# Latent attention of an eight-core Trainium2 kernel: a list schedule with steps in pairs, additions per bank and all projections ahead, in place of a greedy order

## The chip, the cores and the metric

The program runs on all 8 cores of one Trainium2 chip. The metric is the device time of the slowest core in microseconds (us); lower is better. Cores 0 to 3 work on batch 0 and cores 4 to 7 on batch 1; the four cores of a batch share its tokens out. TensorE (PE) multiplies, VectorE (DVE) and ScalarE (ACT) read PSUM, GpSimd (POOL) works beside them, and SyncE (SP) issues most DMAs.

## The reference

The input is x, 2 x 2048 tokens of width 256. Four blocks follow each other, each with a residual: latent attention, a feed-forward part with weights and activations rounded to fp4, rotary attention, and the same feed-forward part. The change concerns the first block and the rounding of the feed-forward weights, which is done beside it:

```python
q = (x @ wq).reshape(Bq, Tq, N_KV, N_REP, HEAD_DIM)      # 8 heads of 128, 2 KV groups
k_lat = (x @ wk_down).reshape(Bq, Tq, N_KV, D_LAT)       # latent width 32
v_lat = (x @ wv_down).reshape(Bq, Tq, N_KV, D_LAT)
k = jnp.einsum('bkhl,ld->bkhd', k_lat, wk_up)
v = jnp.einsum('bkhl,ld->bkhd', v_lat, wv_up)
scores = jnp.einsum('bqhrd,bkhd->bhrqk', q, k) * scale   # causal mask, then softmax
probs = jax.nn.softmax(scores, axis=-1)
y = jnp.einsum('bhrqk,bkhd->bqhrd', probs, v)
return y.reshape(Bq, Tq, N_HEADS * HEAD_DIM) @ wo
```

## The kernel before

Every core computes the latent attention of all 2048 tokens of its batch; what follows (output projection, feed-forward, rotary attention, feed-forward) it does for its own 512 tokens, and from the first matmul of L1727 on both kernels run the same code.

**Units and steps.** The tokens are four chunks of 512. A unit is one chunk of queries for one group of 4 heads, so there are 8 units; unit u belongs to chunk u // 2. A unit of chunk c attends over 4(c+1) key tiles of 128; one key tile is a step. A step has 4 score banks (one per head, 128 keys x up to 512 queries): `scores` (L1065, with L1069 adding the causal mask on a diagonal tile) writes a bank into one of 3 PSUM score buffers, ACT takes the exponential (L1156) into one of 4 buffers of `latent_probs`, `values` (L1084) multiplies the four banks by the latent values and `sums` (L1102) multiplies them by ones for the softmax's denominator. These two use a quarter of the array's columns for each head, four matmuls of 32 columns side by side; the text calls such a stretch of matmuls a tiled run. Per matmul the trace has one or two records (f32 values and sums: two).

**Row maxima.** Before a unit's scores the kernel needs each query's largest score. It computes the scores a first time in `piece` matmuls (L1021, 16(c+1) per unit, 320 in all) into 3 further PSUM buffers (slots); DVE reads each one (L1350, or L1355 with the mask). After a unit's last piece DVE forms the row maxima, `turn` (L1029) transposes them, DVE splits them into two parts (L1371, L1374), and SP puts them in two more rows of the query stack (`load_max`, L915). Only then may the unit's scores start; the maximum is subtracted within the matmul.

**Projections and stacks.** For each chunk: norm statistics, `turn_x`, `query` (L992), `key` (L1002) and `value` (L1010) on PE, split into high and low parts on DVE. SP's `stack(c)` (L900) copies the query parts to the stack in 12 DMAs; POOL's queue copies the keys (L1199). Two chunks' queries fit, so `stack(2)` waits for the last score of unit 1, and `stack(3)` for that of unit 3.

**Closing a unit.** ACT keeps outputs and sums; SP gathers the sums (`gather` below, L922, 4 DMAs), DVE inverts them, SP spreads them again (L927, L932), and POOL divides (L1218). 

**Pairs.** For units 1 to 6 POOL adds the four banks of two steps (L1212, `add_pair`, 128x2048 in place in `latent_probs`), so that one `sums` does for two steps. Units 0 and 7 have a `sums` in every step.

**Weights.** `load_feed_forward` (L710, L711) loads 2.1 MB of feed-forward weights behind `stack(1)`. DVE rounds them in 12 parts (`quantize`, L747 to L755, L1393, L1394) and PE transposes them (L1037, L1048) when no piece is left.

**What sets the order.** `plan` (L125) walks through the steps and puts pieces, projections and closings between scores by estimated due times. Each engine then issues its part of that order; it is fixed when the program is built, and an engine waits at the head of its row for what is not ready.

## Time and profile before

| | us |
|---|---|
| median of 3 runs | 818.48 |
| lowest, highest run | 813.57, 819.02 |
| the profiled execution | 815.14 |
| its span (slowest core, core 1) | 813.3 |
| spans of the 8 cores | 802.6 to 813.3 |
| PE busy in the span | 727.9 (90%) |
| DVE busy | 603.2 (74%) |
| ACT busy | 349.3 (43%) |
| POOL busy | 225.7 (28%) |

The span is the stretch that the hardware profiler covers; the execution's time has 1.8 us more around it. Busy is the sum of an engine's instructions; the clock of PE (PEclk, 1.00 is 2.4 GHz and 0.50 is 1.2 GHz) is what was granted. The latent part ends at about 396 us of the span.

### The profile page before, as it was taken

Reading aid. Unit: us, or ns where it says so; the run is one execution under the profiler, and the core shown is the slowest. Engines: PE = TensorE matmul, PEld = TensorE weight load, DVE = VectorE, ACT = ScalarE, POOL = GpSimd, SP = SyncE. Lnnn points to the kernel's source line nnn. Section 1 sums busy time; section 2 is a strip of 40 time slices with the busy share of each in tenths; the row PEclk is TensorE's granted clock in tenths of the full one; section 3 lists DMA queues with packets and bytes.
Section 4 is the critical chain, followed back from the end, with each engine's and each line's share of the span. In section 5 each row is a group of like instructions: output and inputs, shape, how many; then the busy total and the mean of one; then the engine's idle time right before and its main releaser. Section 6 shows DMA issues by size and latency. Waiting matters only on the chain.

```text
span 813.3 us, 12013 instructions; the slowest of 8 cores (802.6 to 813.3 us)
## 1 busy us (share of the span) xinstructions
PE 727.9 (90%) x3890; PEld 394.6 (49%) x3890; DVE 603.2 (74%) x1468; ACT 349.3 (43%) x721; POOL 225.7 (28%) x181
## 2 busy tenths in 40 slices
PE   3998999999999999969988898999788999999764
PEld 3454444544444443323666677778432233344553
DVE  2684767878788889968499999997549999834523
ACT  0102415545455455636233354545441057677611
POOL 4210124555637367100232234233310000002010
PEclk9988959999999999989999999999867599999966
DMA  8470022013000000000030000000100000000000
GB/s 232 100 203 2 2 61 67 2 33 93 2 1 15 1 15 1 1 15 1 16 63 1 1 0 2 1 1 1 27 2 15 0 2 1 6 12 21 12 16 6
DMA packets 22295, 21.41 MB, mean 26 GB/s; under 512 B 8634, under 2 KB 16828, under 8 KB 22204
## 3 DMA queue, kind: packets, MB, share of 16 engines
q1 hardware_dynamic: 21468, 19.07, 9.2%
q0 software_dynamic: 768, 1.57, 0.8%
q8 instruction: 34, 0.56, 0.3%
q14 instruction: 25, 0.20, 0.1%
HBM read 11.29 MB, written 0.62 MB: 15 GB/s over the span
## 4 chain that ended last, share of the span: by engine, by line
PE 25%; DVE 11%; issue 8%; ACT 4%; POOL 2%; DMA 0%; SPq 0%; POOLq 0%; ACTq 0%; DVEq 0%
PE rotary_ps_slot L1672 5%; PE rotary_ps_out L1712 4%; PE rotary_ps_slot L1751 4%; PE rotary_ps_slot L1768 3%; PE rotary_ps_scores L1694 3%; ACT rotary_probs L1802 2%; DVE rotary_h_work L2112 2%; DVE rotary_h_source L2133 1%; DVE rotary_tile_shift L2088 1%; PE rotary_ps_slot L1731 1%; PE rotary_ps_slot L1626 1%; PE rotary_ps_slot L1760 1%; DVE rotary_h_work L2106 1%; DVE rotary_x_work L2114 1%; PE rotary_ps_slot L1638 1%
## 5 line engine op out<-in xcount | busy, mean ns | idle before, releaser
L1156 ACT ACTIVATE latent_probs<-latent_ps_scores 128x512 f32<-128x512 f32 (+3 forms) x320 | 152.5, 538 | 174.9 <-PE latent_ps_scores L1069 66.2
L1212 POOL TENSOR_TENSOR latent_probs<-latent_probs 128x2048 f32<-128x2048 f32 (+2 forms) x30 | 111.0, 3702 | 143.8 <-ACT latent_probs L1156 143.8
L1350 DVE TENSOR_REDUCE latent_piece_max<-latent_ps_slot 128x1 f32<-128x512 f32 x192 | 120.9, 683 | 20.5 <-PE latent_ps_slot L1021 19.7
L1021 PE MATMUL latent_ps_slot<-latent_k_stack,latent_q_stack 96*128 96x512 f32 (+3 forms) x320 | 120.1, 433 | 2.2 <-DVE latent_piece_max L1355 0.8
L1065 PE MATMUL latent_ps_scores<-latent_q_stack,latent_k_stack 98*128 98x512 f32 (+3 forms) x320 | 117.6, 418 | 4.3 <-DMA latent_q_stack<-latent_max_part 3.1
L1802 ACT ACTIVATE rotary_probs<-rotary_ps_scores 128x512 f32<-128x512 f32 (+3 forms) x160 | 72.2, 551 | 67.5 <-PE rotary_ps_scores L1694 54.3
L1021 PEld LDWEIGHTS latent_ps_slot<-latent_k_stack,latent_q_stack 96*128 96x128 f32 x320 | 58.7, 202 | 73.9 <-issue 70.8
L1065 PEld LDWEIGHTS latent_ps_scores<-latent_q_stack,latent_k_stack 98*128 98x128 f32 x320 | 62.3, 200 | 46.3 <-ACT latent_probs L1156 33.6
L1355 DVE CUSTOM_DVE_ANT_0 latent_ps_slot<-latent_ps_slot,future_q 128x128 f32<-128x128 f32 (+3 forms) x128 | 60.2, 515 | 25.3 <-PE latent_ps_slot L1021 25.2
L1084 PE MATMUL latent_ps_out<-latent_probs,latent_v_tiles 128*32 128x512 f32 (+3 forms) x640 | 76.7, 552 | 0.1
L1672 PE MATMUL rotary_ps_slot<-rotary_k_stack,rotary_q_stack 96*128 96x512 bf16 x160 | 66.0, 454 | 7.2 <-DVE rotary_piece_max L2035 3.7
L2035 DVE TENSOR_REDUCE rotary_piece_max<-rotary_ps_slot 128x1 f32<-128x512 f32 x96 | 58.1, 679 | 5.5 <-PE rotary_ps_slot L1672 5.4
L1768 PE MATMUL rotary_ps_slot<-w_down_T,rotary_hidden_T 128*128 128x256 f32 x240 | 59.5, 400 | 1.3 <-ACT rotary_hidden_T L1839 1.3
L1694 PE MATMUL rotary_ps_scores<-rotary_q_stack,rotary_k_stack 98*128 98x512 bf16 (+3 forms) x160 | 50.4, 362 | 3.2 <-ACT rotary_probs L1802 1.2
L1768 PEld LDWEIGHTS rotary_ps_slot<-w_down_T,rotary_hidden_T 128*128 128x128 f32 x240 | 48.0, 202 | 10.2 <-ACT rotary_hidden_T L1839 2.3
L1102 PE MATMUL latent_ps_sums<-latent_probs,ones 128*32 128x512 f32 (+3 forms) x400 | 50.3, 576 | 0.7 <-ACT latent_sums L1127 0.7
L1975 POOL TENSOR_TENSOR rotary_quantized<-rotary_h_work,rotary_h_scale 128x704 f32<-128x704 f32 x20 | 28.2, 1409 | 79.5 <-DVE rotary_h_work L2112 79.5
L1751 PE MATMUL rotary_ps_slot<-w_gate_up_T_high,rotary_x_high 128*128 128x512 f32 (+1 forms) x120 | 42.4, 436 | 6.0 <-DVE rotary_x_low L2122 2.1
L2037 DVE CUSTOM_DVE_ANT_0 rotary_ps_slot<-rotary_ps_slot,future_own 128x512 f32<-128x512 f32 x64 | 42.1, 724 | 2.3 <-PE rotary_ps_slot L1672 2.2
L2112 DVE SCALAR_TENSOR_TENSOR rotary_h_work<-rotary_h_bits,rotary_h_work 128x704 f32<-128x704 f32 x40 | 35.6, 890 | 7.0 <-ACT rotary_h_bits L1891 6.7
L1961 POOL TENSOR_TENSOR rotary_tile_rstd<-rotary_tile_variance_eps,minus_half 128x1 f32<-128x1 f32 x20 | 12.6, 631 | 99.2 <-DVE rotary_tile_variance_eps L2083 99.1
L1672 PEld LDWEIGHTS rotary_ps_slot<-rotary_k_stack,rotary_q_stack 96*128 96x128 bf16 x160 | 15.3, 102 | 49.8 <-issue 43.7
(187 smaller groups left out, 1092.4 us busy)
## 6 DMA issues: line engine op xcount, KB each, us to landing
latent_q_stack<-latent_q_part SPq DMA_DIRECT2D x48, 128.0 KB, 3.5
x_tok<-in_x SPq DMA_DIRECT2D x4, 512.0 KB, 9.2
latent_inverse<-latent_inverse SPq DMA_DIRECT2D x28, 64.0 KB, 2.0
latent_k_stack<-latent_k_part POOLq DMA_DIRECT2D x24, 64.0 KB, 3.3
raw_gu<-in_w_gu SPq DMA_DIRECT2D x1, 1408.0 KB, 9.9
latent_probs<-in_wqT_a SPq DMA_DIRECT2D x1, 1024.0 KB, 10.7
latent_probs<-in_wo_a SPq DMA_DIRECT2D x1, 1024.0 KB, 9.8
rotary_inverse<-rotary_inverse SPq DMA_DIRECT2D x16, 64.0 KB, 2.0
```

The lines of the kernel that those rows point to most:

```text
L1021: last = nc.tensor.matmul(out[:, 0:w], stacks.q[0:MROW, u % att.ring, row * P:(row + 1) * P], stacks.k[0:MROW, g % att.kv_groups, c * CH:c ...
L1065: last = nc.tensor.matmul(out[:, :, off:], stacks.k[:, g % att.kv_groups, n * P:(n + 1) * P], att.heads_of(stacks.q[:, u % att.ring, bank ...
L1084: last = nc.tensor.matmul(att.heads_of(ps_o[32 * h:32 * h + 32, :], off), stacks.v[:, n, vg:vg + 32], att.heads_of(probs[:, s % att.probs_ ...
L1156: nc.scalar.activation(att.heads_of(probs[:, s % att.probs_slots, bank], off), att.heads_of(ps_s[number % SCORE_BANKS][:], off), ACT.Exp, ...
L1212: nc.gpsimd.tensor_tensor(both, both, more, ALU.add).then_inc(pair_added, 1)
L1350: nc.vector.reduce_max(piece_max[:, u, row, c:c + 1], scored, AX_X).then_inc(slot_read, 1)
L1355: nc.vector.tensor_tensor_reduce(out=scored, in0=scored, in1=future[:, CH - w:CH], scale=1.0, scalar=3 * NEG, op0=ALU.add, op1=ALU.max, ac ...
L1672: nc.tensor.matmul(out[:, 0:w], stacks.q[0:MROW, own_chunk, row * P:(row + 1) * P], stacks.k[0:MROW, 0, c * CH:c * CH + w], start=True, st ...
L1694: last = nc.tensor.matmul(out[:, :, off:], stacks.k[:, 0, n * P:(n + 1) * P], att.heads_of(stacks.q[:, units[u][1], bank * CH:(bank + 1) * ...
L1751: last = nc.tensor.matmul(out[:, 0:hi - lo], part[:, c, :], w[:, c, lo:hi], start=n == 0 and c == 0, stop=n == 2 and c == DC - 1)
L1768: last = nc.tensor.matmul(out[:, 0:D], hidden_t[:, c, :], w_down[:, c, :], start=c == 0, stop=c == HB - 1)
L1802: nc.scalar.activation(att.heads_of(probs[:, s % att.probs_slots, bank], off), att.heads_of(ps_s[number % SCORE_BANKS][:], off), ACT.Exp, ...
```

## The change

The latent attention has a function of its own, `attend_latent`, and its order comes from `plan_latent`: jobs with durations and dependencies are put on the engines by a list scheduler (`Plan`, which the rotary part already used). What differs in the code:

- The four chunks are projected before the first score; before, the fourth projection and part of the third stood among unit 0's steps.
- Steps go in pairs. `values` (L1015) does both steps of a pair in one tiled run, and `sums` (L1038) stands right behind it. Tiled runs fall from 119 to 41.
- The addition of a pair is made bank by bank on POOL (L1203, 128x512, 144 of them) into new buffers `both` (2), for all units but 0 and 1. The part of a diagonal step that its partner lacks is summed directly (L1024). The columns of the sums matmuls fall from 90112 to 77824. Scores (320), pieces (320) and values (320) are as many as before.
- ACT takes over the normalization, the high halves of queries and keys, and the copies of the values from DVE; POOL takes the last multiplication of the weight rounding (L1213).
- SP loads the weights behind `stack` of the third chunk (`WEIGHTS_AFTER = 2`), and the order of SP's row is another (below). The rounding stands among the pieces of units 3 to 7, the transposes (L964, L975) ahead of unit 7's first score.

```diff
-PAIRED = range(1, 7)
+SUM_BUFFERS = 2
+WEIGHTS_AFTER = 2
...
-    def paired(self, u, n):
-        return self.sums_apart and u in PAIRED and (u < len(self.units) - 1 or n < self.units[u][1] * CHUNK_TILES)
+    def added(self, pair):
+        return self.units[self.steps[2 * pair][0]][1] > 0
...
-LATENT = Attention("latent", 8, 32, F32R, 2, [(0, 0), (1, 0), (0, 1)], 2, 32, 128 ** -0.5, T, 3, 4, 2, 120.0)
+LATENT_PLACES = (0, 1, 2, 3)
+LATENT = Attention("latent", 8, 32, F32R, 2, [(0, 0), (1, 0), (0, 1)], 2, 32, 128 ** -0.5, T, 3, 4, 2, LATENT_PLACES, ranks={"values": 6})
...
-def plan(att):
...
+def plan_latent(att):
...
+    for j, c in enumerate(att.chunk_order):
+        before = (j - att.buffers + 1) * att.groups - 1
+        p.job("stack", "SP", ("stack", c), 7200, [("from", "query", c, DC - 1)] + ([("scores", *steps[last_step[before]], last_row)] if before >= 0 else []), lands=3400)
+        if j == WEIGHTS_AFTER:
+            p.job("stack", "SP", ("load_weights",), 4500, lands=9000)
...
+    for n in range(parts):
+        for k in range(8):
+            p.job("round", "DVE", ("round", n, k), (450, 100, 220, 460, 200, 200, 460, 460)[k],
+                  [("round", n, k - 1) if k else ("load_weights",)] + (earlier("scale_w", n - 1) if k == 1 else []), port=k > 2)
+        p.job("scale_w", "POOL", ("scale_w", n), 900, [("round", n, 7)], port=True)
...
+    banks = [(*steps[s + i], bank) for s in range(0, len(steps), 2) for bank in range(GH) for i in range(2)]
...
+    urgency.update({"stack": 0, "round": 4, "turn_w_PE": 7, "turn_w_ACT": 7, "turn_w_DVE": 7, "scale_w": 1,
+                    "piece": 3, "read": 2, "sums": 3.9, "values": 4, "scores": 5, "exp": 2, "add": 0.5})
...
-def attend(nc, kept, att, raw, inputs, weights, stacks, probs, o_t):
...
+def attend_latent(nc, kept, att, raw, inputs, stacks, probs, o_t):
...
+                    if op[0] == "stack":
+                        c = op[1]
+                        place = att.chunk_order.index(c)
+                        first = place * att.groups % att.ring
+                        for m in range(DC):
+                            wait_freed(sp, ("query", c, m))
+                        if place >= att.buffers:
+                            u = (place - att.buffers + 1) * att.groups - 1
+                            sp.wait_ge(scores_ready, scored(*att.steps[2 * last_pair[u] + 1], GH - 1))
+                        for j, (qp, _) in enumerate(att.pairs):
+                            to = slice(32 * j, 32 * j + 32)
+                            for h in range(GH):
...
+                    elif op[0] == "gather":
+                        u = op[1]
+                        sp.wait_ge(sums_kept, u + 1)
+                        wait(sp, inverse_ready, u - 1)
...
-                def values(op):
-                    _, u, n = op
-                    g, c = units[u]
-                    off, _ = att.first(u, n)
-                    s = step_number[u, n]
-                    pe.wait_ge(probs_ready, GH * (s + 1))
-                    if n == 0:
-                        wait(pe, out_kept, u)
-                    vg = g % att.kv_groups * 32
-                    for h in range(GH):
-                        last = nc.tensor.matmul(att.heads_of(ps_o[32 * h:32 * h + 32, :], off), stacks.v[:, n, vg:vg + 32],
-                                                att.heads_of(probs[:, s % att.probs_slots, h], off), start=n == 0, stop=n == (c + 1) * tiles - 1)
-                    last.then_inc(probs_used, 1)
+                def values(op):
+                    pair = op[1]
+                    u = att.steps[2 * pair][0]
+                    g, c = units[u]
+                    end = (c + 1) * tiles - 1
+                    pe.wait_ge(probs_ready, 2 * GH * (pair + 1))
+                    if att.steps[2 * pair][1] == 0:
+                        wait(pe, out_kept, u)
+                        if pair not in added:
+                            wait(pe, sums_kept, u)
+                    vg = g % att.kv_groups * 32
+                    for s in (2 * pair, 2 * pair + 1):
+                        n = att.steps[s][1]
+                        off, _ = att.first(u, n)
+                        for h in range(GH):
+                            last = nc.tensor.matmul(ps_o[32 * h:32 * h + 32, off:], stacks.v[:, n, vg:vg + 32], probs[:, s % att.probs_slots, h, off:],
+                                                    start=n == 0, stop=n == end)
+                    for s in (2 * pair, 2 * pair + 1):
+                        n = att.steps[s][1]
+                        off, until = att.first(u, n)[0], CH
+                        if pair in added:
+                            until = att.first(u, att.steps[2 * pair + 1][1])[0] if s == 2 * pair else off
+                        if until > off:
+                            for h in range(GH):
+                                last = nc.tensor.matmul(ps_n[32 * h:32 * h + 32, off:until], kept["ones"][:], probs[:, s % att.probs_slots, h, off:until],
+                                                        start=n == 0, stop=n == end)
+                    last.then_inc(values_summed, 1)
-                def sums(op):
-                    _, u, n = op
-                    if att.paired(u, n):
-                        pe.wait_ge(pair_added, sum(other in sums_number and att.paired(*other) for other in att.steps[:step_number[u, n] + 1]))
-                        first = n - 1
-                    else:
-                        first = n
-                    off, _ = att.first(u, first)
-                    if first == 0:
-                        wait(pe, sums_kept, u)
-                    for h in range(GH):
-                        last = nc.tensor.matmul(ps_n[32 * h:32 * h + 32, off:CH], kept["ones"][:], probs[:, step_number[u, first] % att.probs_slots, h, off:CH],
-                                                start=first == 0, stop=n == (units[u][1] + 1) * tiles - 1)
-                    last.then_inc(sums_used, 1)
+                def sums(op):
+                    pair = op[1]
+                    u, n = att.steps[2 * pair + 1]
+                    off, _ = att.first(u, n)
+                    pe.wait_ge(pair_added, GH * sums_at(pair))
+                    if n == 1:
+                        wait(pe, sums_kept, u)
+                    for h in range(GH):
+                        last = nc.tensor.matmul(ps_n[32 * h:32 * h + 32, off:], kept["ones"][:], both[:, added.index(pair) % SUM_BUFFERS, h, off:],
+                                                start=n == 1, stop=n == (units[u][1] + 1) * tiles - 1)
+                    last.then_inc(sums_made, 1)
...
+                def normalize(c):
+                    act.wait_ge(have_shift, c + 1)
+                    if c >= 1:
+                        wait_filled(act, ("turn_x", c - 1, DC - 1))
+                    for t in range(tiles):
+                        last = nc.scalar.activation(xn[:, t, :], x[:, c * tiles + t, :], ACT.Identity, bias=shift[:, c % 2, t:t + 1],
+                                                    scale=rstd[:, c % 2, t:t + 1])
...
-                def add_pair(u, n):
-                    s, (off, _) = step_number[u, n], att.first(u, n)
-                    pool.wait_ge(probs_ready, GH * (s + 1))
-                    pool.wait_ge(probs_used, s)
-                    both, more = probs[:, (s - 1) % att.probs_slots, :, off:], probs[:, s % att.probs_slots, :, off:]
-                    added[0] += 1
-                    nc.gpsimd.tensor_tensor(both, both, more, ALU.add).then_inc(pair_added, 1)
-                    pool.wait_ge(pair_added, added[0])
...
+                    elif op[0] == "add":
+                        _, pair, bank = op
+                        u, n = att.steps[2 * pair + 1]
+                        off, _ = att.first(u, n)
+                        a = added.index(pair)
+                        pool.wait_ge(probs_ready, scored(u, n, bank))
+                        if a >= SUM_BUFFERS and bank == 0:
+                            pool.wait_ge(sums_made, a - SUM_BUFFERS + 1)
+                        nc.gpsimd.tensor_tensor(both[:, a % SUM_BUFFERS, bank, off:], probs[:, 2 * pair % att.probs_slots, bank, off:],
...
+                    elif op[0] == "scale_w":
+                        n = op[1]
+                        pool.wait_ge(round_step, 8 * n + 8)
+                        nc.gpsimd.tensor_tensor(by_block(weight_parts[n]), by_block(work[:]), spread_blocks(scale[:]), ALU.mult).then_inc(rounded, 1)
```

On SP, around the third chunk's stack. Before; L900 is `stack`, L915 `load_max`, L922 `gather`, L927 and L932 `spread`, L710 and L711 the weights:

```order
L900 DMA latent_q_stack<-latent_q_part 32x2x512 x24
L710 DMA raw_gu<-in_w_gu 128x11x256
L711 DMA raw_down<-in_w_down 128x2x704
L915 DMA latent_q_stack<-latent_max_part 1x16x128 x4
L922 DMA latent_sums_sq<-latent_sums 32x1x16 x4
L915 DMA latent_q_stack<-latent_max_part 1x16x128 x2
L927 DMA latent_inverse<-latent_inverse_sq 128x16
L932 DMA latent_inverse<-latent_inverse 32x512 x4
L900 DMA latent_q_stack<-latent_q_part 32x2x512 x12
```

After; L849 is `stack`, L858 `load_max`, L866 `gather`, L871 and L876 `spread`, L701 and L702 the weights:

```order
L858 DMA latent_q_stack<-latent_max_part 1x16x128 x4
L866 DMA latent_sums_sq<-latent_sums 32x1x16 x4
L871 DMA latent_inverse<-latent_inverse_sq 128x16
L876 DMA latent_inverse_all<-latent_inverse 32x512 x4
L849 DMA latent_q_stack<-w_gate_up_T_high 32x2x512 x4
L849 DMA latent_q_stack<-w_gate_up_T_low 32x2x512 x4
L849 DMA latent_q_stack<-w_gate_up_T_high 32x2x512 x4
L701 DMA raw_gu<-in_w_gu 128x11x256
L702 DMA raw_down<-in_w_down 128x2x704
L866 DMA latent_sums_sq<-latent_sums 32x1x16 x4
L858 DMA latent_q_stack<-latent_max_part 1x16x128 x2
```

The two DMAs of unit 2's `load_max` stood ahead of the third chunk's 12 stack DMAs; now they stand behind these, behind both weight loads and behind the gather of unit 1. At the fourth chunk it is the same: `load_max` of unit 4 stood ahead of the stack, and is now behind it and behind unit 3's gather.

On PE, at the end of unit 1, where unit 2's maxima are closed. Before; L1021 is a piece, L1029 the `turn` of unit 2, L1065 and L1069 a score:

```order
L1021 MATMUL latent_ps_slot<-latent_k_stack,latent_q_stack 128x384 x3
L1021 MATMUL latent_ps_slot<-latent_k_stack,latent_q_stack 128x512 x8
L1029 MATMUL latent_ps_slot<-ident,latent_row_max 16x128
L1065 MATMUL latent_ps_scores<-latent_q_stack,latent_k_stack 128x128
L1069 MATMUL latent_ps_scores<-future_k,ident 128x128
L1021 MATMUL latent_ps_slot<-latent_k_stack,latent_q_stack 128x512 x2
L1065 MATMUL latent_ps_scores<-latent_q_stack,latent_k_stack 128x128
L1069 MATMUL latent_ps_scores<-future_k,ident 128x128
```

After; L949 is a piece, L956 the `turn` of unit 2, L991 a score (the first row of it is unit 2's first), L1015 values and L1024 sums of unit 1:

```order
L1015 MATMUL latent_ps_out<-latent_probs,latent_v_tiles 32x256 x4
L1015 MATMUL latent_ps_out<-latent_probs,latent_v_tiles 32x128 x4
L1024 MATMUL latent_ps_sums<-latent_probs,ones 32x256 x4
L1024 MATMUL latent_ps_sums<-latent_probs,ones 32x128 x4
L949 MATMUL latent_ps_slot<-latent_k_stack,latent_q_stack 128x512 x8
L956 MATMUL latent_ps_slot<-ident,latent_row_max 16x128
L949 MATMUL latent_ps_slot<-latent_k_stack,latent_q_stack 128x512 x4
L949 MATMUL latent_ps_slot<-latent_k_stack,latent_q_stack 128x128 x4
L949 MATMUL latent_ps_slot<-latent_k_stack,latent_q_stack 128x512 x4
L949 MATMUL latent_ps_slot<-latent_k_stack,latent_q_stack 128x256 x4
L949 MATMUL latent_ps_slot<-latent_k_stack,latent_q_stack 128x512 x3
L991 MATMUL latent_ps_scores<-latent_q_stack,latent_k_stack 128x512
```

Before, unit 2's `turn` stood ahead of four score banks of unit 1 (the last three rows show the first two). Now all of unit 1 stands ahead of it, and between it and unit 2's first score there are 19 pieces of unit 3 and nothing else.

On PE, in unit 7, the last one. Before; L1037 is a transpose of weights, L1065 a score, L1084 values, L1102 sums:

```order
L1037 MATMUL latent_ps_slot<-ident,raw_gu 128x128 x3
L1065 MATMUL latent_ps_scores<-latent_q_stack,latent_k_stack 128x512 x3
L1084 MATMUL latent_ps_out<-latent_probs,latent_v_tiles 32x512 x4
L1065 MATMUL latent_ps_scores<-latent_q_stack,latent_k_stack 128x512
L1102 MATMUL latent_ps_sums<-latent_probs,ones 32x512 x4
```

After; L964 and L975 are transposes of weights, L991 a score, L1015 values, L1038 sums:

```order
L964 MATMUL latent_ps_slot<-ident,raw_gu 128x128 x3
L975 MATMUL latent_ps_slot<-ident,raw_down 128x128 x10
L975 MATMUL latent_ps_slot<-ident,raw_down 64x128 x2
L991 MATMUL latent_ps_scores<-latent_q_stack,latent_k_stack 128x512 x11
L1015 MATMUL latent_ps_out<-latent_probs,latent_v_tiles 32x512 x8
L1038 MATMUL latent_ps_sums<-latent_both,ones 32x512 x4
L991 MATMUL latent_ps_scores<-latent_q_stack,latent_k_stack 128x512 x8
```

A pair of steps had four tiled runs with scores between them; it has one now, and the transposes stand ahead of the unit.

## Rows read from the trace of the kernel before

**Rows 1.** Busy time by stage, core 1 (columns named in the first line).

```profile
core 1: us, PE busy (x) PEld busy (x) DVE busy (x) ACT busy (x) POOL busy (x), PEclk, DMA share, GB/s
...
100.00:126.00 26.00, 23.90 (x91) 12.12 (x83) 17.04 (x48) 5.92 (x15) 7.66 (x9) 0.61 0.36 83
126.00:331.00 205.00, 203.88 (x1213) 94.21 (x1212) 173.22 (x362) 107.51 (x228) 115.70 (x39) 1.00 0.08 18
...
353.00:396.00 43.00, 42.54 (x295) 16.80 (x293) 25.04 (x54) 22.69 (x47) 1.28 (x1) 0.95 0.03 7
```

**Rows 2.** Timeline of PE, 63 to 80 us (start us, us, instruction, count).

```profile
63.93 0.79 PE L1065 MATMUL latent_ps_scores<-latent_q_stack,latent_k_stack 98*128 98x512 f32 x1 [3.14 <-DMA latent_q_stack<-latent_max_part]
...
68.62 4.69 PE L992 MATMUL latent_ps_slot<-latent_out,w_q_absorbed 128*128 128x512 f32 x8
...
76.91 0.36 PE L1021 MATMUL latent_ps_slot<-latent_k_stack,latent_q_stack 96*128 96x256 f32 x1
```

**Rows 3.** Timeline of PE, 98 to 115 us.

```profile
101.79 5.85 PE L1021 MATMUL latent_ps_slot<-latent_k_stack,latent_q_stack 96*128 96x384 f32 x10 [0.28 <-DVE latent_piece_max L1350]
...
113.80 0.78 PE L1065 MATMUL latent_ps_scores<-latent_q_stack,latent_k_stack 98*128 98x512 f32 x1
```

**Rows 4.** Timeline of SP's queue, 25 to 130 us (start us, us over all of a row).

```profile
48.70 0.58 SPq L710 DMA_DIRECT2D raw_gu<-in_w_gu  x1
...
95.53 2.41 SPq L922 DMA_DIRECT2D latent_sums_sq<-latent_sums  x4
110.20 1.15 SPq L915 DMA_DIRECT2D latent_q_stack<-latent_max_part  x2
...
114.94 9.68 SPq L900 DMA_DIRECT2D latent_q_stack<-latent_q_part  x12
```

**Rows 5.** DMA issues, 0 to 60 us (KB each, median us from issue to landing).

```profile
raw_down<-in_w_down SPq DMA_DIRECT2D x1, 704.0 KB, 11.0
...
raw_v_up<-in_wv_upT SPq DMA_DIRECT2D x1, 16.0 KB, 7.6
```

**Rows 6.** DMA issues, 105 to 145 us.

```profile
latent_q_stack<-latent_max_part SPq DMA_DIRECT2D x4, 8.0 KB, 1.8
```

**Rows 7.** Timeline of PE, 250 to 258 us.

```profile
252.52 1.07 PE L1102 MATMUL latent_ps_sums<-latent_probs,ones 128*32 128x512 f32 x8
253.41 1.04 PE L1084 MATMUL latent_ps_out<-latent_probs,latent_v_tiles 128*32 128x512 f32 x8
...
256.66 1.06 PE L1084 MATMUL latent_ps_out<-latent_probs,latent_v_tiles 128*32 128x512 f32 x8
257.65 0.74 PE L1021 MATMUL latent_ps_slot<-latent_k_stack,latent_q_stack 96*128 96x512 f32 x2
```

**Rows 8.** Timeline of PE in unit 7, two windows of 329 to 360 us.

```profile
331.10 1.97 PE L1065 MATMUL latent_ps_scores<-latent_q_stack,latent_k_stack 98*128 98x512 f32 x4 [0.56 <-ACT latent_probs L1156]
...
339.25 1.07 PE L1102 MATMUL latent_ps_sums<-latent_probs,ones 128*32 128x512 f32 x8
...
342.57 1.06 PE L1102 MATMUL latent_ps_sums<-latent_probs,ones 128*32 128x512 f32 x8
...
352.56 1.12 PE L1037 MATMUL latent_ps_slot<-ident,raw_gu 128*128 128x128 f32 x4 [7.04 <-DVE raw_gu L1394]
...
356.93 0.85 PE L1037 MATMUL latent_ps_slot<-ident,raw_gu 128*128 128x128 f32 x4
357.53 0.47 PE L1065 MATMUL latent_ps_scores<-latent_q_stack,latent_k_stack 98*128 98x512 f32 x1
```

**Rows 9.** Timeline of ACT in unit 7.

```profile
340.78 1.57 ACT L1156 ACTIVATE latent_probs<-latent_ps_scores 128x512 f32<-128x512 f32 x3 [0.83 <-PE latent_ps_scores L1065]
```

**Rows 10.** Timeline of POOL and DVE, 323 to 331 us.

```profile
324.28 3.45 POOL L1212 TENSOR_TENSOR latent_probs<-latent_probs 128x1536 f32<-128x1536 f32 x1 [1.48 <-ACT latent_probs L1156]
324.33 3.44 DVE L748 TENSOR_SCALAR latent_quant_scale<-latent_quant_peak 128x22 f32<-128x22 f32 x1
```

**Rows 11.** Group of POOL, shapes apart (count, busy us, mean ns).

```profile
L1212 POOL TENSOR_TENSOR latent_probs<-latent_probs 128x512 f32<-128x512 f32 x6 | 7.7, 1277 | 9.7 <-ACT latent_probs L1156 9.6
```

901 lines of the change are left out of this document (402 added, 499 removed).

## Prediction

> **What bounds the kernel now.** I read the busy time by stage first, then the timeline of PE around each boundary of it, then SP's queue, and last what DVE and POOL do where they run together. By stage, PE is busy 203.88 of 205 us from 126 to 331, at a clock of 1.00 [rows 1]: the middle of the latent part is PE-bound, with DVE close behind at 173.22. The losses lie at its two ends. From 100 to 126 the clock is 0.61, a mix of its two levels of 1.2 and 2.4 GHz [rows 1]; ahead of it, from 101.79, PE is held by DVE, which takes 5.85 us for ten pieces [rows 3]. In unit 7 PE waits 7.04 us for the rounded weights [rows 8], and that unit runs from 331.10 to about 395. What follows (from L1727 on) is the same code in both kernels, so the sum is over three stretches: start to the first score of unit 2 (113.80 now [rows 3]), from there to the first score of unit 7 (331.10 [rows 8]), and unit 7 (about 64.0 us).
>
> **1. Start to unit 2's first score: +9.7 us.** The third chunk's projection stands now between 68.62 and 76.91, behind unit 0's first score at 63.93 [rows 2]; it moves ahead of that score, as does the rest of the projections that stood there. That is 8.3 us, of which I take 0.5 off for copies that go to ACT: first score of unit 0 at 71.7. From there to unit 1's last score, now 63.93 to 113.60, 49.7 us, there go the 8.3 us of projection, 7.7 us of ten DVE-gated pieces that then come after unit 1 (5.85 us and 0.28 us ahead of them [rows 3], and I take 1.6 more for the row maximum behind them), about 3.5 us for 13 further pieces that move too, at 0.27 each (an estimate from the two of 0.74 us with overlapping ends [rows 7]), and 1.5 us for 8 tiled runs fewer (12 to 4, at the price of part 2). So unit 1 ends at 71.7 + 28.8 = 100.5.
>
> Behind it stands SP's queue. Its stack of the third chunk waits for unit 1's last score, and `load_max` of unit 2, which stood ahead of it at 110.20, is now behind the 12 stack DMAs (9.68 us), the two weight loads (0.58 and as much again, some 1.4), and the gather (2.41) [rows 4]. The transfer itself then takes its 1.15 us of issue and 1.8 us of landing [rows 4, 6], with 0.5 us off for what overlaps: 100.5 + 9.7 + 1.4 + 2.4 + 2.5 = 116.5, or 2.7 later than now. PE has 28 pieces in that time, gated by DVE at 0.585 us each [rows 3], 16 us, which just hides it. But 2.1 MB of weights are under way in the same queue. At the start of the kernel a 16 KB load behind large ones took 7.6 us to land, and the 704 KB load 11.0 us [rows 5], against 1.8 us for the maxima when the queue is clear [rows 6]. If the maxima land with the weights, it is 111.6 (weights issued) + 11 + some, about 123.5. The ends are +2.7 and +11; I take +9.7, since the 16 KB load is the nearest row.
>
> A rule of the Trainium skill ("DMA: Bandwidth & Descriptors", section "Queues, rings and completion order") speaks of this: descriptors in one ring are consumed in order, though completion isn't first in, first out by issuing engine. By its first half the small load waits for what was queued before it; by its second it could land early. The 7.6 us of the 16 KB load agree with the first half, and no row shows a small load that passed a big one.
>
> **2. Unit 2's first score to unit 7's: +12.5 us** on 217.3.
> - Tiled runs: units 2 to 6 have 77 now and 28 after, and nearly as many columns. Eight records take 0.89 us to the next start where another tiled run follows and 0.99 where another matmul follows [rows 7], so leaving costs 0.10; entering I take at as much (no row parts it). 49 x 0.20 = -9.8 (range -5 to -12).
> - The nine groups of weight transposes come in from unit 7: 0.60 us each (356.93 to 357.53 [rows 8]) is 5.4, and 2.1 more where the last four stand in a row and wait for their readers: +7.5.
> - Now PE is at the low clock until about 126 [rows 1], 12 us behind unit 2's first score, in which half the work is lost; that start falls away: -6.
> - The last 29 us of unit 6 now have no pieces between the scores, and the scores wait for exponentials of 0.52 us [rows 9]; pieces of unit 7 fill this: -3 (0 to -6).
> - Fourth chunk: its stack waits for unit 3's last score. `load_max` of unit 4, now ahead of it, comes behind 9.68 + 2.41 us [rows 4] and lands 14.3 us after that score. PE has 12 pieces of unit 5 for that, about 7.5 us: hole of +6.8.
> - Unit 6: its `turn` comes behind ten pieces and three transposes, and only six pieces (3.5 us) cover the split on DVE, 1.15 of issue and 1.8 of landing [rows 4, 6], behind a `spread` on SP: +4 (0 to 8).
> - Clock behind the holes. The one row of such a stretch shows 0.61 over 26 us [rows 1] after a stretch of short waits on DVE. Three holes (units 2, 4, 6) may each bring some us of it: +7 (0 to 14).
> - POOL and DVE. Where an addition of POOL (3.45 us) begins 0.05 us ahead of an instruction of the rounding on DVE, that one takes 3.44 us [rows 10], and DVE stands. Now this happens in unit 6 alone, where DVE has time. After, the rounding stands among the pieces, and DVE is already at 173 of 205 us [rows 1], with the 12 roundings (some 39 us) coming in against copies going out to ACT. The additions are shorter, 1.28 us for a bank [rows 11]. At 12 x 7 instructions the most is 12 x 7 x 1.28 = 107 us of DVE's time, of which a few per cent meet PE: +4 (0 to 16).
> - Unit 6's last values and sums stood behind unit 7's first scores and are now ahead: +2.
>
> Sum: -9.8 + 7.5 - 6 - 3 + 6.8 + 4 + 7 + 4 + 2 = +12.5.
>
> The Trainium skill ("SBUF — State Buffer", section "SBUF: two separate sides") calls the port pair that DVE and GpSimd share an exclusive lock, held for the whole instruction. The 3.44 us row agrees. By that rule every addition holds DVE's two-input instructions as long as it runs itself, which stands against this change, as it puts the rounding where DVE has least time; it is rival B.
>
> **3. Unit 7: -15.4 us.** The wait of 7.04 us goes, since the weights are rounded before [rows 8]. The nine transposes go, 5.4 us. A step without piece takes 3.32 us (339.25 to 342.57 [rows 8]), a pair 6.64. After, a pair has 16 records of values (0.85 + 0.99), 8 of sums (0.99) and 8 scores behind one another. With three banks free, the run of 2.8 us hides three exponentials of the eight (8 x 0.52 = 4.2 [rows 9]); then ACT waits for PE's next score, about 1.9 us: 6.1 a pair. Six full pairs give 6 x 0.5 = 3.0. The diagonal ones are taken as now. That makes -15.4 (range -12 to -18). Low clock at its start, 0.95 mean over 353 to 396 [rows 1], isn't counted.
>
> **Sum.** 9.7 + 12.5 - 15.4 = +6.8 on the profiled execution's 815.14: 821.9. That execution lies 3.3 us under the median of 818.48, within the runs shown (813.57 to 819.02). I say 822. A measurement of this kernel tells about 1% (8 us) from no change; 822 is 0.4% over the median, so this is no change.
>
> **Rivals.**
> - A, faster: the holes are covered. The maxima land 1.8 us after their issue although weights are under way (7 us less in part 1), the clock stays up behind short holes (7 less), the rounding meets few additions (4 less), and part of the hole of unit 4 is filled as its pieces run slower on DVE than I take them (3 less). That is 822 - 21 = 801. For it: part 3 and the tiled runs (-25 together) are read from rows and hardly fail. Against it: SP's order is fixed, and the stack's 9.7 us stand ahead of the maxima twice.
> - B, slower: DVE becomes the bound in units 3 to 6. The place is the rounding among pieces, the price 1.28 us for each of its instructions that meets an addition [rows 11]. DVE has 205 - 173 = 32 us free; a rounding of 39 us uses that up except for what goes to ACT (about 20 us). It decides once more than some ten collisions stand in a unit: at 40% of 84 instructions, 0.4 x 84 x 0.64 (half an addition each) = 21 us of DVE, with 16 of them on PE: 822 + 12 = 834 and up to 838.
> - C, the same time by another way: what part 1 loses is given back, because unit 3's 19 pieces are done in the hole and not later. I counted these as work that leaves the stretch after; if it is worth more (19 x 0.27 = 5 us), 817.
>
> **How the numbers follow.** Forecast with C: 0.40 (within 1%: 810.3 to 826.7, nearly all). A: 0.31. B, or all holes with a low clock behind each: 0.29. Range 798 to 838: from A's 801 less 3 for the tiled runs' upper price, to B's end. Faster by over 1% 0.31, within 1% 0.38, slower by over 1% 0.31 (0.02 of the forecast's chance lie above the bound).
>
> **What would show it.** In the timeline of PE: unit 0's first score at 71 to 73, unit 1's last at about 100, unit 2's first at 123 (at 116 to 117 the maxima landed early), idle time there released by the DMA of the maxima; 6 to 8 us of the same ahead of unit 4; unit 7 in 47 to 51 us without a wait on DVE. In the groups of DVE: the rounding's two-input instructions (L752, L1393 of before) at 0.6 to 0.8 us mean; over 1.3 is rival B, and then PE's idle time in units 3 to 6 is released by DVE's reads of pieces. The prediction is wrong if unit 2's first score is before 112, if unit 7 takes over 55 us, or if DVE is idle under 5% from unit 3 to 6.

## The result, and the profile after

| | before | after |
|---|---|---|
| median of 4 runs, us | 816.09 (813.57 to 819.02) | 824.35 (821.70 to 827.81) |
| ratio, 95% interval | | 1.0104 (1.0068 to 1.0140) |
| profiled execution, us | 815.14 | 827.81 |
| span of the slowest core, us | 813.3 (core 1) | 826.0 (core 2) |
| mean span of the 8 cores, us | 808.9 | 819.1 |
| first matmul of the part behind (L1727, now L1644), slowest core | 396.98 | 404.44 |
| the same, mean of 8 cores | 395.6 | 400.2 |
| from there to the span's end, mean of 8 cores | 413.3 | 418.9 |

Ratios, and the mean spans in the table of the experiments, leave out executions in a slower state, in which the cores of one die ran longer at a lower granted clock or the whole lay over 1.5% above the fastest; medians are of all.

The changed kernel is about 1% slower. The forecast was 822 us and "no change", with 798 to 838 as the range. The last three rows already say that the loss has two halves: some 4.6 us in the latent part, and 5.6 us in a part whose code didn't change. The means are worked out from each core's span and the first row of that matmul in its timeline.

The busy times of the page, after:

```profile
PE 734.4 (89%) x3938; PEld 416.6 (50%) x3938; DVE 569.2 (69%) x1416; ACT 368.6 (45%) x763; POOL 279.2 (34%) x307
```

DVE gave work away (603.2 before) and POOL took work on (225.7). PE is 6.5 us busier, though the latent part has no more matmuls than before and fewer columns of sums. The clock fits that: its mean over the span is 0.888 on core 2 here and was 0.916 on core 1 before, and matmuls take longer at the lower clock.

Busy time by stage, core 2 of the changed kernel:

```profile
core 2: us, PE busy (x) PEld busy (x) DVE busy (x) ACT busy (x) POOL busy (x), PEclk, DMA share, GB/s
...
110.00:125.00 15.00, 10.86 (x23) 6.36 (x24) 10.54 (x33) 0.08 (x1) 0.00 (x0) 0.52 0.68 179
...
180.00:196.00 16.00, 12.07 (x58) 7.02 (x58) 14.28 (x41) 2.44 (x5) 1.24 (x3) 0.68 0.49 110
...
240.00:286.00 46.00, 43.06 (x279) 22.34 (x278) 42.28 (x94) 21.70 (x46) 26.92 (x26) 0.99 0.04 8
286.00:296.00 10.00, 8.95 (x24) 5.63 (x23) 9.20 (x19) 4.04 (x8) 3.95 (x4) 0.55 0.11 30
296.00:350.00 54.00, 53.13 (x356) 27.10 (x355) 43.64 (x91) 30.82 (x66) 35.81 (x33) 1.00 0.01 2
350.00:404.00 54.00, 50.48 (x292) 19.92 (x292) 0.32 (x2) 32.14 (x69) 36.79 (x33) 0.91 0.02 6
```

There are three stretches at a clock of 0.52 to 0.68, at 110, 180 and 286 us. These are the holes ahead of units 2, 4 and 6. The first lies about where the kernel before had its own (0.61 from 100 to 126 [rows 1]); the other two are new and fall where PE was busy 203.88 of 205 us before. In unit 7 DVE has next to nothing left to do (0.32 us).

The hole ahead of unit 2, in PE's timeline (the answer to [rows 3]):

```profile
110.65 0.61 PE L956 MATMUL latent_ps_slot<-ident,latent_row_max 128*16 128x128 f32 x2 [1.61 <-DVE latent_row_max L1276]
...
123.69 0.76 PE L949 MATMUL latent_ps_slot<-latent_k_stack,latent_q_stack 96*128 96x512 f32 x1 [3.08 <-DVE latent_piece_max L1267]
124.25 0.63 PE L991 MATMUL latent_ps_scores<-latent_q_stack,latent_k_stack 98*128 98x512 f32 x1
```

SP's queue there (the answer to [rows 4]):

```profile
108.53 2.52 SPq L849 DMA_DIRECT2D latent_q_stack<-w_gate_up_T_high  x4
111.09 0.59 SPq L701 DMA_DIRECT2D raw_gu<-in_w_gu  x1
111.72 0.80 SPq L702 DMA_DIRECT2D raw_down<-in_w_down  x1
112.56 2.74 SPq L866 DMA_DIRECT2D latent_sums_sq<-latent_sums  x4
115.34 1.32 SPq L858 DMA_DIRECT2D latent_q_stack<-latent_max_part  x2
```

and how long the small loads took, 105 to 150 us (KB each, median us from issue to landing; the answer to [rows 6]):

```profile
latent_sums_sq<-latent_sums SPq DMA_DIRECT2D x4, 2.0 KB, 8.4
latent_q_stack<-latent_max_part SPq DMA_DIRECT2D x4, 8.0 KB, 4.5
```

The 2 KB gather of unit 1's sums, queued behind 2.1 MB of weights, took 8.4 us. The 4.5 us of the maxima are a median over two units: unit 2's two transfers, behind the weights, took 7.1 and 7.3 us, unit 3's at 139 us, when the queue is clear, 1.8 and 1.9. PE's row names DVE as what it waited for; DVE's own timeline says what DVE waited for:

```profile
122.91 0.25 DVE L1294 RECIPROCAL latent_inverse_sq<-latent_sums_sq 128x16 f32<-128x16 f32 x1 [3.21 <-DMA latent_sums_sq<-latent_sums]
```

The inversion of the sums stands in DVE's row among the reads of unit 3's pieces. While it waited for its 2 KB, pieces were not read, slots not freed, and PE stood. This is a wait handed on: DMA to DVE to PE.

Unit 7, PE's timeline (the answer to [rows 8]):

```profile
350.49 0.94 PE L991 MATMUL latent_ps_scores<-latent_q_stack,latent_k_stack 98*128 98x512 f32 x3
351.95 4.21 PE L991 MATMUL latent_ps_scores<-latent_q_stack,latent_k_stack 98*128 98x512 f32 x8 [0.52 <-ACT latent_probs L1131]
...
364.19 1.92 PE L1015 MATMUL latent_ps_out<-latent_probs,latent_v_tiles 128*32 128x512 f32 x16
366.05 0.73 PE L991 MATMUL latent_ps_scores<-latent_q_stack,latent_k_stack 98*128 98x512 f32 x2
...
370.47 1.92 PE L1015 MATMUL latent_ps_out<-latent_probs,latent_v_tiles 128*32 128x512 f32 x16
372.21 1.04 PE L1038 MATMUL latent_ps_sums<-latent_both,ones 128*32 128x512 f32 x8
...
376.76 3.60 PE L1015 MATMUL latent_ps_out<-latent_probs,latent_v_tiles 128*32 128x512 f32 x16
```

A pair takes 6.28 and 6.29 us at the full clock (364.19 to 370.47 to 376.76), against 6.64 before. The run at 376.76 takes 3.60 us for the same 16 records, and so does the first one of the unit (356.10, 3.64 us): the clock fell twice inside unit 7.

The kernel before, at the start of its unit 7 on core 1; the first row is unit 6's last score and the second unit 7's first three:

```profile
328.06 0.33 PE L1065 MATMUL latent_ps_scores<-latent_q_stack,latent_k_stack 98*128 98x128 f32 x1
...
328.27 1.05 PE L1065 MATMUL latent_ps_scores<-latent_q_stack,latent_k_stack 98*128 98x512 f32 x3
...
331.10 1.97 PE L1065 MATMUL latent_ps_scores<-latent_q_stack,latent_k_stack 98*128 98x512 f32 x4 [0.56 <-ACT latent_probs L1156]
```

Unit 7 began at 328.27 us and not at 331.10, where [rows 8] and the prediction put its first score; 331.10 is its fourth. With this mark the stages compare as follows (first scores of units 2 and 7, first matmul of the part behind):

| stage | slowest cores, before, after, us | mean of 8 cores, before, after, us | forecast |
|---|---|---|---|
| start to unit 2 | 113.80, 124.25 (+10.5) | 115.1, 123.2 (+8.1) | +9.7 |
| unit 2 to unit 7 | 214.5, 226.2 (+11.8) | 212.2, 224.0 (+11.8) | +12.5 |
| unit 7 | 68.7, 53.95 (-14.8) | 68.4, 52.9 (-15.4) | -15.4 |
| the part behind | 416.3, 421.6 (+5.2) | 413.3, 418.9 (+5.6) | 0 |

### The profile page after: what moved, and what is told of

The parts are those of the page before. It is cut to its first block, busy times and chain, and to the rows that moved or that the text cites. A ratio compares the mean times of both kernels' runs of the same rounds, so it can differ in the third digit from the quotient of the medians.

```text
span 826.0 us, 12917 instructions; the slowest of 8 cores (813.1 to 826.0 us)
## 1 busy us (share of the span) xinstructions
PE 734.4 (89%) x3938; PEld 416.6 (50%) x3938; DVE 569.2 (69%) x1416; ACT 368.6 (45%) x763; POOL 279.2 (34%) x307
## 4 chain that ended last, share of the span: by engine, by line
PE 25%; DVE 10%; issue 8%; ACT 4%; POOL 2%; DMA 1%; SPq 0%; POOLq 0%; ACTq 0%; DVEq 0%
PE rotary_ps_slot L1589 5%; PE rotary_ps_slot L1668 4%; PE rotary_ps_slot L1685 4%; PE rotary_ps_out L1629 3%; PE rotary_ps_scores L1611 3%; ACT rotary_probs L1719 2%; DVE rotary_h_work L2029 2%; DVE rotary_h_source L2050 1%; DVE rotary_tile_shift L2005 1%; PE rotary_ps_slot L1555 1%; PE rotary_ps_slot L1543 1%; PE rotary_ps_slot L1648 1%; PE rotary_ps_slot L1644 1%; PE rotary_ps_slot L1677 1%; DVE rotary_h_work L2023 1%
## 5 line engine op out<-in xcount | busy, mean ns | idle before, releaser
L1131 ACT ACTIVATE latent_probs<-latent_ps_scores 128x512 f32<-128x512 f32 (+1 forms) x320 | 148.6, 545 | 162.7 <-PE latent_ps_scores L991 95.0
L1203 POOL TENSOR_TENSOR latent_both<-latent_probs 128x512 f32<-128x512 f32 (+2 forms) x144 | 155.6, 1106 | 104.0 <-ACT latent_probs L1131 103.2
L949 PE MATMUL latent_ps_slot<-latent_k_stack,latent_q_stack 96*128 96x512 f32 (+3 forms) x320 | 131.3, 464 | 13.4 <-DVE latent_piece_max L1267 5.4
L991 PE MATMUL latent_ps_scores<-latent_q_stack,latent_k_stack 98*128 98x512 f32 (+1 forms) x320 | 120.6, 424 | 2.2 <-ACT latent_probs L1131 1.9
L949 PEld LDWEIGHTS latent_ps_slot<-latent_k_stack,latent_q_stack 96*128 96x128 f32 x320 | 65.1, 214 | 67.7 <-issue 61.2
L991 PEld LDWEIGHTS latent_ps_scores<-latent_q_stack,latent_k_stack 98*128 98x128 f32 x320 | 65.2, 206 | 28.6 <-ACT latent_probs L1131 17.2
L1015 PE MATMUL latent_ps_out<-latent_probs,latent_v_tiles 128*32 128x512 f32 (+3 forms) x640 | 73.1, 578 | 0.4 <-ACT latent_probs L1131 0.4
L1987 DVE TENSOR_TENSOR x_tok<-x_tok,rotary_ps_slot 128x256 f32<-128x256 f32 x16 | 6.6, 415 | 55.5 <-PE rotary_ps_slot L1644 55.5
```

The source lines that it names most:

```text
L949: nc.tensor.matmul(free_slot(op)[:, 0:w], stacks.q[0:MROW, u % att.ring, row * P:(row + 1) * P], stacks.k[0:MROW, g % att.kv_groups, c * C ...
L991: last = nc.tensor.matmul(out[:, off:], stacks.k[:, g % att.kv_groups, n * P:(n + 1) * P], stacks.q[:, u % att.ring, bank * CH + off:(bank ...
L1015: last = nc.tensor.matmul(ps_o[32 * h:32 * h + 32, off:], stacks.v[:, n, vg:vg + 32], probs[:, s % att.probs_slots, h, off:], start=n == 0 ...
L1131: nc.scalar.activation(probs[:, s % att.probs_slots, bank, off:], ps_s[number % SCORE_BANKS][:, off:], ACT.Exp, scale=att.scale).then_inc( ...
L1203: nc.gpsimd.tensor_tensor(both[:, a % SUM_BUFFERS, bank, off:], probs[:, 2 * pair % att.probs_slots, bank, off:], probs[:, (2 * pair + 1) ...
```

## The experiments

Each ratio is to runs of the kernel before on the same chip, whose median was 815.45 us beside e1, e2, e5 and e7, 818.30 beside e3, e4, e6 and e8, and 819.21 beside e9 to e12. "Mean span" is the mean over the eight cores' spans and all executions of the run that count; the kernel before had 807.7, 807.8 and 809.1 us on these three chips. "Latent end" is the start of L1644's (or L1727's) first matmul, "part behind" the span less that, both as means of the eight cores of one profiled execution; "unit 2" is the first score of unit 2, the same mean (123.2 in the profile after, 124.2 in its repeat).

| run | median us | ratio (95%) | mean span | unit 2 | latent end | part behind |
|---|---|---|---|---|---|---|
| before | 816.09 | | 807.7 to 809.1 | 115.1 | 395.6 | 413.3 |
| after | 824.35 | 1.0104 (1.0068 to 1.0140) | 818.0 | 123.2 | 400.2 | 418.9 |
| e8 after again | 824.54 | 1.0102 (1.0073 to 1.0130) | 817.8 | 124.2 | 399.4 | 419.0 |
| e1 weights early | 824.14 | 1.0086 (1.0055 to 1.0118) | 816.2 | 119.9 | 397.2 | 418.1 |
| e2 maxima first | 824.38 | 1.0105 (1.0050 to 1.0161) | 819.4 | 124.8 | 401.1 | 418.1 |
| e3 no rounding | 819.05 | 1.0032 (0.9997 to 1.0068) | 813.2 | 123.7 | 395.2 | 417.3 |
| e4 no additions | 818.45 | 1.0031 (1.0008 to 1.0053) | 812.8 | 123.1 | 393.9 | 417.9 |
| e5 fill | 820.76 | 1.0066 (1.0031 to 1.0102) | 814.5 | 124.1 | 399.6 | 415.8 |
| e6 split runs (one run) | 827.66 | | 821.9 | 123.1 | 400.9 | 420.9 |
| e7 before, weights late | 825.93 | 1.0104 (1.0064 to 1.0144) | 814.9 | 114.4 | 400.7 | 411.8 |
| e9 places 0, 1, 3, 2 | 823.86 | 1.0045 (0.9996 to 1.0095) | 811.5 | 125.5 | 392.0 | 419.8 |
| e10 before, pairs in unit 7 | 824.20 | 1.0095 (1.0067 to 1.0124) | 818.6 | 115.4 | 405.4 | 413.9 |
| e11 before, fill in unit 7 | 815.86 | 0.9983 (0.9964 to 1.0002) | 811.1 | 113.1 | 391.7 | 418.3 |
| e12 early and fill | 821.49 | 1.0065 (1.0034 to 1.0097) | 814.8 | 123.3 | 400.3 | 413.5 |

**e8, the changed kernel again.** No edit.

> The changed kernel again, beside the others on one chip. Both theories: ratio 1.007 to 1.014, unit 2's first score at 123 to 125 on the slower cores, unit 7 in 50 to 53 us.

1.0102 came out, and unit 2's first score at 121.8 to 126.3 by core: the 1% is there a second time, the spread of this mark over the cores is 4.5 us and more than I had given it. Unit 7 takes 52.3 us on the mean (52.9 in the first profile).

**e1 and e2: what stands behind the weights.** e1:

```diff
+                sp_order = [op for op in order if op != ("load_weights",)]
+                sp_order.insert(sp_order.index(("stack", 1)) + 1, ("load_weights",))
-                for op in order:
+                for op in sp_order:
```

> Edit: the changed kernel with its two weight loads moved on SP's row alone, from behind the third chunk's stack to behind the second's; every other row as it is. Theory: in the hole ahead of unit 2 the gathered sums (8.4 us to land) and the maxima wait behind 2.1 MB of weights, DVE's inversion holds the pieces, and PE is idle 3.08 us there. Then the 2 KB gather lands in about 2 us, the idle time goes, unit 2's first score comes at 120 to 121 in place of 124.2, and the whole is 3 to 5 us shorter (ratio to before about 1.005). Rival 1: the 12 stack DMAs ahead hold it all the same, or the 19 pieces at DVE's pace do: unit 2's first score stays within 1 us, ratio 1.010. Rival 2: the clock hangs on the idle time, then it rises earlier and over 6 us come back.

e2 has the same two lines for `("load_max", 2)`, put ahead of `("load_weights",)`.

> Edit: the changed kernel with unit 2's maxima on SP's row ahead of the weight loads; the gather of unit 1's sums stays behind them. Theory (what held PE was DVE's inversion, which waits for the gather, and not the maxima): the maxima land in about 2 us, but PE still idles some 3 us behind DVE, and unit 2's first score stays at 123 to 125; ratio as the changed kernel's 1.010. Rival (my prediction's wording, the maxima are what is late): unit 2's first score at 120 or 121 and 3 us less.

DVE's group of inversions from 105 to 130 us, e1 first, then e2:

```profile
L1296 DVE RECIPROCAL latent_inverse_sq<-latent_sums_sq 128x16 f32<-128x16 f32 x1 | 0.2, 249 | 0.0
```

```profile
L1296 DVE RECIPROCAL latent_inverse_sq<-latent_sums_sq 128x16 f32<-128x16 f32 x1 | 0.3, 253 | 6.5 <-DMA latent_sums_sq<-latent_sums 6.5
```

In e1 the gather landed in 1.7 us and the wait is gone; unit 2 starts 3.3 to 4.3 us earlier and the latent part ends 2.2 to 3.0 us earlier. The total's interval overlaps with that of no gain (1.0055 to 1.0118), so in time the gain is not shown, in the trace it is. With the queue clear unit 2 starts at 119.9 and not at the 116.5 of the prediction's sum: from unit 1's last score PE has the 28 pieces at DVE's pace and the `turn` between them, some 18.5 us where the prediction had 16 for the pieces. In e2 the maxima landed in 1.8 us, and it helped nothing: the gather went one place back in the queue, DVE waited 4.6 us on the mean of the cores (6.5 on the slowest) where it had waited 3.2 and 3.8 in the two profiles of the changed kernel, and unit 2 started no earlier. So it was the gather and not the maxima.

**e7: the late weights alone, in the kernel before.**

```diff
-                        if op[1] == 1:
+                        if op[1] == 2:
                             inputs.load_feed_forward(sp)
```

> Edit: the kernel before with its weight loads behind the third chunk's stack, as the change has them; unit 2's maxima stay ahead of that stack. Theory: the late load costs only what stands behind it in SP's row; here that is the gather of unit 1's sums, whose inversion on DVE stands among unit 3's pieces, so at most 3 to 5 us are lost around 125 to 135 and perhaps a lower clock; ratio 1.000 to 1.006. Rival: a bulk load disturbs that stretch wherever the small loads stand: ratio 1.008 or more.

This one line costs as much as the whole change: 1.0104, where I expected 1.006 at the most; the size is the rival's. The mechanism is the expected one. DVE's timeline at unit 3's pieces, core 6:

```profile
142.77 0.25 DVE L1416 RECIPROCAL latent_inverse_sq<-latent_sums_sq 128x16 f32<-128x16 f32 x1 [4.90 <-DMA latent_sums_sq<-latent_sums]
```

The kernel before waits 0.0 us at this instruction on every core. What the wait brings with it shows in the cores beside each other, windows of core 4 (which waits 0.0 us here too) and core 6 of this run, then core 6 of the kernel before:

```profile
130.00:150.00 20.00, 20.00 (x131) 9.93 (x130) 16.84 (x41) 8.11 (x20) 10.60 (x4) 1.00 0.11 31
130.00:150.00 20.00, 15.33 (x81) 6.96 (x77) 11.55 (x30) 8.45 (x16) 7.59 (x2) 0.83 0.48 135
```

```profile
130.00:150.00 20.00, 20.00 (x129) 10.31 (x126) 16.28 (x44) 10.14 (x24) 11.06 (x4) 1.00 0.06 17
```

The six cores that wait 2.8 us or more have a clock of 0.67 to 0.83 in these 20 us; the two that wait 0.0 and 0.5 us have 1.00, as all eight cores of the kernel before, though the same weights are under way. So it is the wait, and the low clock with it, and not the bulk load as such: the rival's reason is not borne out, and my 3 to 5 us had no size for what the clock costs. The latent end is 5.1 us later on the mean, and 9.2 us on the latest core (407.94 against 398.70). The mean span of the four runs is 7.2 us above that of the kernel before, so the 1% is a loss on the cores in general and not only on the slowest. With e1 this says that the late load is a true loss of the change, but not that taking it away gives 1% back: in e1 the 19 pieces at DVE's pace still stand there.

**e3 and e4: the rounding and the additions.** e3:

```diff
-                    elif op[0] == "round":
-                        round_part(op)
...
-                        nc.gpsimd.tensor_tensor(by_block(weight_parts[n]), by_block(work[:]), spread_blocks(scale[:]), ALU.mult).then_inc(rounded, 1)
...
-                    pe.wait_ge(rounded, GU_PARTS)
+                    pe.wait_ge(raw.ffn_loaded, 32)
```

e4:

```diff
-                        nc.gpsimd.tensor_tensor(both[:, a % SUM_BUFFERS, bank, off:], probs[:, 2 * pair % att.probs_slots, bank, off:],
-                                                probs[:, (2 * pair + 1) % att.probs_slots, bank, off:], ALU.add).then_inc(pair_added, 1)
...
-                        last = nc.tensor.matmul(ps_n[32 * h:32 * h + 32, off:], kept["ones"][:], both[:, added.index(pair) % SUM_BUFFERS, h, off:],
+                        last = nc.tensor.matmul(ps_n[32 * h:32 * h + 32, off:], kept["ones"][:], probs[:, (2 * pair + 1) % att.probs_slots, h, off:],
...
-                            act.wait_ge(pair_added, GH * added.index(before) + bank + 1)
+                            act.wait_ge(sums_made, sums_at(before))
```

> Edit: the changed kernel without the rounding of the feed-forward weights (the 96 instructions on DVE and the 12 on POOL are left out, so the weights stay as loaded); order else unchanged. Theory: among the pieces of units 3 to 6 the rounding costs what my term of +4 says, since DVE is busy 92% from 240 to 286 and PE idles 13 us in all ahead of pieces: the time from unit 2's first score to unit 7's falls by 4 to 8 us of 226. Rival B (DVE is the bound there): it falls by 12 us or more. Rival: rounding lies in DVE's free time and under 2 us come back.

> Edit: the changed kernel without POOL's 144 additions; a pair's sums matmul reads the second step's exponentials alone, so the denominators lack half their terms. Theory: additions cost through the rounding's two-input instructions only; L1321 on DVE, now 0.80 us mean, falls to 0.53, which frees some 9 to 12 us of DVE's time, and PE gets 1 to 3 us back. Unit 7 doesn't change by over 1 us. Rival: PE waits for the additions (L1038 behind L1203), then unit 7 and others get 5 us or more back.

From unit 2's to unit 7's first score the mean of the cores is 224.0 and 222.8 us in the two profiles of the changed kernel, 218.3 in e3 and 219.4 in e4: 5.1 and 4.0 us come back. In time both show: their ratios of 1.0032 and 1.0031 lie apart from the 1.0102 of the changed kernel on the same chip, as do the mean spans, 813.2 and 812.8 against 817.8. The rounding's groups on DVE of the changed kernel, 125 to 350 us, core 2:

```profile
L1321 DVE TENSOR_TENSOR latent_round_work<-latent_round_work,latent_round_bits 128x352 f32<-128x352 f32 x24 | 19.3, 802 | 0.4
L1315 DVE TENSOR_TENSOR latent_round_work<-raw_gu,latent_round_quotient 128x352 f32<-128x352 f32 x8 | 8.2, 1021 | 0.1
```

The same two in e4, without additions (L1309 and L1303 there):

```profile
L1309 DVE TENSOR_TENSOR latent_round_work<-latent_round_work,latent_round_bits 128x352 f32<-128x352 f32 x24 | 12.5, 519 | 0.4
L1303 DVE TENSOR_TENSOR latent_round_work<-raw_gu,latent_round_quotient 128x352 f32<-128x352 f32 x8 | 4.2, 519 | 0.1
```

Alone such an instruction takes 0.525 us in the kernel before, too (L1393, 337 to 352 us). Without additions even the one-input L1319 fell, from 423 to 343 ns, and the scale's 128x22 instruction (L1311) from 545 to 172. All of the rounding on DVE in this window takes 57 us with the additions and 39 without: they slow it by half again. The reverse hardly holds: an addition of 128x512 takes 1.30 us on the mean beside the rounding and 1.28 in e3 without it. The Trainium skill, "SBUF — State Buffer", section "SBUF: two separate sides", calls the port pair of the two engines an exclusive lock; DVE's side of it agrees, and on POOL's side these means show next to no waiting. What comes back in PE's time is 4 to 5 us in this stretch. That is an upper bound for the collisions: e3 takes away the whole rounding, and e4 also what else the additions hold. The theory of e4 had 1 to 3 us of PE's time and got 4.0; unit 7 gave 1 to 1.5 us (51.5 against 52.9 and 52.3), not the rival's 5. Rival B's 12 us are not there.

**e6: the price of a boundary.** In unit 7 a matmul of 128 columns behind each step's values:

```diff
+                        if u == len(units) - 1:
+                            nc.tensor.matmul(slots[0][:, 0:P], kept["ident16"][:], kept["future_k"][:], start=True, stop=True)
```

> Edit: the changed kernel with one small matmul of 128 columns (nothing reads it) behind each step's values in unit 7: 16 of them. Each pair's tiled run is cut in two. Theory: leaving a tiled run costs 0.10 us and entering one as much; with the matmul's own 0.06 to 0.1 that is 0.3 us for the cut in a pair, 8 cuts and 8 matmuls more at places where a run would go on with sums: 16 x 0.28, unit 7 longer by 4 to 5 us unless the exponentials on ACT hide it. Rival: a boundary costs nothing, and unit 7 is longer by under 1.5 us.

PE's timeline in unit 7, core 5:

```profile
362.05 1.06 PE L1019 MATMUL latent_ps_out<-latent_probs,latent_v_tiles 128*32 128x512 f32 x8
363.04 0.23 PE L1022 MATMUL latent_ps_slot<-future_k,ident 128*128 128x128 bf16 x1
363.20 1.06 PE L1019 MATMUL latent_ps_out<-latent_probs,latent_v_tiles 128*32 128x512 f32 x8
364.20 0.23 PE L1022 MATMUL latent_ps_slot<-future_k,ident 128*128 128x128 bf16 x1
```

Eight records take 0.99 and 1.00 us ahead of a small matmul and that matmul 0.16, together 2.15 for the two steps; in the changed kernel the same 16 records take 1.86 to the next score (364.19 to 366.05). So the cut costs 0.29 with the matmul in it, and leaving and entering together some 0.2 by estimate, with 0.06 to 0.1 taken off for the matmul itself, as I took it. But unit 7 got only 1.7 to 2.3 us longer (54.6 against 52.9 and 52.3 on the mean), where I expected 4 to 5, and is nearer to the rival's 1.5: the 16 cuts are paid at under half their price, I think because PE waits for ACT between the runs anyway (0.22 us and slow scores behind it), which no run here parts. It is one execution.

**e5 and e12: the clock in the hole.** Behind each of the 19 pieces ahead of unit 2's first score, two matmuls of 512 columns:

```diff
+                    if last_score < n < first_score and op[0] == "piece":
+                        wait(pe, probs_ready, free_bank - SCORE_BANKS + 1)
+                        for _ in range(2):
+                            nc.tensor.matmul(ps_s[free_bank % SCORE_BANKS][:], stacks.k[0:MROW, 0, 0:P], stacks.k[0:MROW, 0, 0:CH], start=True, stop=True)
```

> Edit: the changed kernel with two more matmuls of 512 columns, into a free score buffer, behind each of the 19 pieces between unit 1's last score and unit 2's first (work that no output needs). Theory: the granted clock of about 0.50 from 110 to 125 comes from PE's idle stretches between pieces that wait for DVE; filled, the clock stays at 1.00 there and in the first us of unit 2, and unit 2 to the end loses 3 to 6 us less. The pieces themselves are at DVE's pace, so unit 2's first score moves by under 1 us. Rival: the clock in this stretch doesn't hang on those gaps: it stays near 0.5, the added 38 matmuls take 0.43 us each, 16 us, and the time is up to 10 us longer.

The edit's condition also takes in the nine pieces between unit 1's last score and the `turn`, 28 in all. Windows of e5's core 4:

```profile
110.00:125.00 15.00, 13.46 (x63) 10.42 (x62) 11.28 (x34) 0.00 (x0) 0.00 (x0) 1.00 0.68 180
```

The clock went from 0.52 to 1.00 in the same stretch, so it does hang on PE's short gaps there. And yet unit 2 starts and the latent part ends where they did (124.1; 399.6 against 399.4 and 400.2): these pieces go at DVE's pace at either clock. The total's interval (1.0066, 1.0031 to 1.0102) overlaps with that of no gain, but the mean span of its nine runs is 3.4 us below the changed kernel's (814.5 against 818.0 and 817.8), and in the profile some 3 us are found in the part behind, 415.8 against 418.9. My theory was right on the clock and wrong on where it pays.

e12 has e1's and e5's edits together.

> Edit: the changed kernel with both the early weight loads on SP's row and the filling matmuls between the 19 pieces ahead of unit 2. Theory: the two act on different things, the idle time behind DVE's inversion (3 us) and the clock (4 us), so they add: ratio 1.002 to 1.005, latent part ending at 395 to 397 on the mean of the cores. Rival: they give back the same us: ratio as with the filling alone, 1.0066.

1.0065, as the filling alone: the rival. Unit 2 starts at 123.3 and not at 119.9, and the early weights give nothing. I think that PE's 56 added matmuls set the start then; no run parts that.

**e10: pairs in unit 7, in the kernel before.**

```diff
-PAIRED = range(1, 7)
+PAIRED = range(1, 8)
```

> Edit: the kernel before with its additions of pairs on POOL for unit 7 too (12 of its 16 steps): one part of the change alone. Theory: unit 7 loses 6 tiled runs of sums at 0.99 us, 6 us; but each addition takes 4.59 us on POOL and stands against the rounding on DVE, for which PE waits 7.04 us at the unit's start; with 6 additions across it that wait grows by up to 4 us. Sum -2 to -6, ratio 0.993 to 0.998. Rival: the wait for the rounded weights takes all of it: ratio 1.000 to 1.005.

Slower, 1.0095, where theory and rival had at most 1.005. PE's wait for the rounded weights, which was 7.04 us [rows 8], and DVE's rounding behind it, core 2, 325 to 365 us:

```profile
363.56 1.12 PE L1037 MATMUL latent_ps_slot<-ident,raw_gu 128*128 128x128 f32 x4 [15.06 <-DVE raw_gu L1394]
```

```profile
L1393 DVE TENSOR_TENSOR latent_q_part<-latent_q_part 128x352 f32<-128x352 f32 x7 | 7.9, 1132 | 0.2
L1394 DVE TENSOR_TENSOR raw_gu<-latent_q_part,latent_quant_scale 128x352 f32<-128x352 f32 x7 | 7.9, 1131 | 0.2
```

I had given the additions up to 4 us of extra wait; they cost 8.0. A second wait of 3.5 us for the weights of `raw_down` comes later in the unit (L1048, none before), and the clock over the whole unit is 0.88 on core 2 against 0.93; together they outweigh the six tiled runs that go, and unit 7 takes 77.7 us on the mean in place of 68.4. Pairing more steps without moving the rounding away first is a loss. That is the side of the change that its own order gets right.

**e11: does the rest period in unit 7 matter later?** In the kernel before, 24 matmuls of 512 columns where PE waits for the weights:

```diff
+                    if op[1] == 0:
+                        for _ in range(24):
+                            nc.tensor.matmul(free_slot(op)[:], stacks.k[0:MROW, 0, 0:P], stacks.k[0:MROW, 0, 0:CH], start=True, stop=True)
```

> Edit: the kernel before with 24 matmuls of 512 columns ahead of the first weight transpose of unit 7, where PE waits 7.04 us for DVE (about 5.4 us of work that no output needs, into the slot that the transpose then overwrites). It asks why the part behind the latent one, the same code, takes 413.3 us on the mean of the cores before and 418.9 after. Theory (what PE did ahead of it carries over; before has a rest of 7 us at 345 to 352, the change has none): the part behind goes from 413 to 417 or more. Rival (the rest in unit 7 has nothing to do with it): it stays at 410 to 414, and the start of L1727's first matmul moves by under 1 us, or is earlier by up to 2 as the clock stays up.

Windows right behind the wait, the kernel before (core 1) and then e11 (core 2):

```profile
353.00:360.00 7.00, 7.00 (x37) 2.79 (x35) 2.77 (x4) 2.82 (x5) 1.28 (x1) 0.68 0.15 40
```

```profile
353.00:360.00 7.00, 6.26 (x42) 2.83 (x43) 3.77 (x8) 2.77 (x5) 0.00 (x0) 1.00 0.19 42
```

The clock is 1.00 where it was 0.68. Unit 7 takes 66.5 us on the mean in place of 68.4, as I gave it; the latent part ends 3.9 us earlier (391.7), but 2.0 of these are there at unit 7's first score, ahead of the edit, and are spread between executions. The part behind takes 418.3 in place of 413.3, as the theory had it. The ten runs bear that out: their mean span is 2.0 us above that of the kernel before on this chip (811.1 against 809.1), though the latent part is shorter. In the slowest core's time nothing is left (0.9983, interval 0.9964 to 1.0002).

**e9: another order of the chunks.**

```diff
-LATENT_PLACES = (0, 1, 2, 3)
+LATENT_PLACES = (0, 1, 3, 2)
```

> Edit: the changed kernel with its chunks' places as 0, 1, 3, 2, one number table; the list scheduler makes the rest, so every row changes. Theory: the last unit has 12 steps in place of 16 and so a shorter stretch without pieces (2 pairs of 6.1 us of PE that have no pieces beside them now), but units 4 and 5 (chunk 3) need 64 pieces each, 30 us of DVE's time each ahead of their first scores, while units 2 and 3 give only 8 steps of cover: PE waits for DVE there, 10 us or more lost. Ratio 1.015 or more. Rival: DVE catches up, since the total of pieces is the same, and the shorter tail wins: ratio 1.000 or less.

Not slower than the change: 1.0045. Six of eight cores end their latent part at 385.6 to 391.2 us, ten earlier than the change's, two at 401.8 and 404.0, and these two (6 and 7) have a mean clock of 0.873 and 0.869 over their span where the others have 0.894 to 0.900. The mean span is 811.5, 2.4 us above the kernel before on this chip, where the change's is 10 above. My loss of 10 us didn't come; the shorter stretch without pieces is the likely reason, though every row changed with the order. Why two cores fall out is open. No version tried beats the kernel before by a measurable amount.

## Why the prediction came out as it did

- **Start to unit 2: right in size, by luck in part, and wrong in its releaser.** Forecast 123.5, measured 123.2 and 124.2 on the mean of the cores, and unit 0's first score at 73.1 for 71.7, unit 1's last at 101.4 for 100.5. Two errors cancel in the 123.5: with the queue clear unit 2 starts at 119.9 (e1) for 116.5, and the weights cost 3.3 to 4.3 us for 7. And the sentence that the maxima land with the weights, and that the 28 pieces "just hide" the rest, missed: pieces are read by DVE, and DVE's row has the inversion in it, which waits for the gather. e2 shows the difference. The Trainium skill ("DMA: Bandwidth & Descriptors", section "Queues, rings and completion order"), weighed there, agrees in both halves. The small loads issued behind the two big ones took 7.1 to 9.1 us in place of 1.8; and three of the four gathers landed at 121.6 to 122.1 us, up to 0.6 us ahead of the 704 KB load (122.2) that was issued before them.
- **Unit 2 to unit 7: +12.5 forecast, +11.8 measured**, on the slowest cores and on the mean. The stretches at low clock came where the holes were forecast, at 0.68 ahead of unit 4 and 0.55 ahead of unit 6. The collisions had +4; e3 and e4 allow 4 to 5 at the most. The hole of unit 4 was not 6 to 8 us of idle time released by the maxima, as the last part had it, but some 3.6 us of short waits released by DVE (183.57, 185.66 and 193.17 us) and pieces run at the low clock. So the sum fits better than that term does; the other terms were not measured one by one.
- **Unit 7: -15.4 forecast, -14.8 measured** on the slowest cores and -15.4 on the mean. The marks are not the prediction's: it took 331.10 for the unit's first score, 2.8 us late, and 395 for its end, 2 us early, which made the unit "about 64.0 us" where it was 68.7. Its terms are differences and don't use these, and the +2 for unit 6's last values and sums is right only for the true mark; but its sign "unit 7 in 47 to 51 us" comes of them, and 53.95 was measured. Within the unit a pair came at 6.28 for 6.1 us. The step that I left out by name, low clock within this unit, was not nothing: 0.91 over 350 to 404, with two runs of 3.4 us to the next start where it is 1.74 at the full clock. What paid for it isn't parted by a run; the kernel before had low clock in its unit 7, too, 0.68 from 353 to 360.
- **The part behind: 0 forecast, +5.6 measured** (+5.2 on the slowest cores). "What follows is the same code in both kernels, so the sum is over three stretches" is the step that failed. Sum of the latent terms +6.8, measured +7.5 on the slowest cores and +4.6 on the mean; with the part behind +12.7 on the profiled executions, and +8.3 by the medians. The forecast stood 3.5 us over the runs' median then known and was 2.4 us short of the result. That it came so near is luck: some 5 us came from a part that it put at nothing, while the latent part lost 4.6 us on the mean and not 6.8.
- **"No change" with 0.38** was the likeliest case only just, and slower by over 1% (0.31) is what the ratio 1.0104 is nearest to; its interval holds both.
- Rival A (801) needed maxima that land 1.8 us after their issue beside the weights, and clocks that stay up: neither came. Rival B's price is refuted by e3 and e4. Rival C had no sign.

## What to carry to other kernels

A small transfer that an in-order engine waits for must not be queued behind a bulk load, and the harm shows where that engine's row stands, not where the transfer is used: follow an idle row's releaser one engine further. Before steps are paired with additions on POOL, move DVE's rounding out of their way: here they made it half again as long and hardly waited themselves. And a stage that is gained in the first half can be given back in the second by the clock alone; compare the parts that share their code as well.

## What the runs showed of the hardware that was not expected

The part behind the latent one, the same instructions, takes between 409.5 and 422.1 us by core over all profiles, with many of the lengths near 409.8, 417.5 and 421.7. The clock goes with the length: the time at 1.2 GHz in this part is 83 us on the mean of the cores before and 97 after, and over the 112 cores of the fourteen profiles this time and the length of the part have a correlation of 0.91. The kernel before and its variants with an idle stretch in unit 7 (7 to 15 us) have means of 413.3, 411.8 and 413.9; all kernels without one 417.3 to 420.9, among them e11, which only fills that stretch; and the two with the filled hole at 110 us 415.8 and 413.5. The two kernels part first where PE comes out of a stretch at the low clock. Core 5 of the kernel before (409.8), then core 5 of the changed one (420.9), both from 194 to 210 us behind their start:

```profile
592.70:600.70 8.00, 7.08 (x41) 3.18 (x39) 4.13 (x14) 1.79 (x4) 1.47 (x3) 0.91 0.00 1
600.70:608.70 8.00, 6.57 (x37) 3.83 (x38) 3.23 (x9) 6.17 (x12) 1.39 (x4) 0.57 0.02 3
```

```profile
589.77:597.77 8.00, 8.00 (x27) 2.23 (x25) 2.92 (x10) 1.04 (x2) 0.00 (x0) 0.50 0.00 0
597.77:605.77 8.00, 6.09 (x28) 4.37 (x27) 2.91 (x12) 2.13 (x5) 2.87 (x6) 0.50 0.00 0
```

The clock is back at 0.91 for a window in the one, before it falls again (0.57), and at 0.50 for both windows in the other, for the same code. By e11, what PE does at 345 us changes what is granted over 200 us later. The direction isn't simple (filling unit 7 lengthened the part behind, filling the hole at 110 us shortened it), each length comes from one profiled execution (the mean spans of all runs bear out e5 and e11), and by what rule the clock carries this over stays open.
